# A fused decoder layer on one core: three cross score products and the first layer norm ahead of the last attention bursts, and the second batch's projection, layer norm and transposes in two halves

## The edit

Batch 0's projection and residual stand earlier in group 6, its inverse deviation on GpSimd two key tiles earlier, its normalization ahead of the routing constants. Three cross score products instead of two stand within the last group, and their maxima, differences and sums are put around its output on DVE. The second batch's projection, residual, layer norm and transposes work on tiles 4 and 5 and then 6 and 7, in banks of their own. Five filler products on PE (`WARM_NORM`) go. Waits follow the three parts.

```diff
-WARM_NORM = 5
+PARTS = (range(0, QT), range(QT, QT + 2), range(QT + 2, NT))
...
-        PREP_BANK = (0, 6)
+        ATTN_T_BANK = (0, 6, 3)
+        X1_BANK = (1, 7, 6)
+        XN2_T_BANK = (0, 6, 6)
...
+            st_d(0)
+            o_copy(NG - 1)
+            st_d(1)
+            for p in (1, 2):
+                act.wait_ge(s["attn_tr"], p + 1)
+                act.wait_ge(s["x1_mm"], 1)
+                copy(attn_t[:, in_batch(p)], bank(ATTN_T_BANK[p])[:, in_batch(p)]).then_inc(s["attn_t_ready"], 1)
+            act.wait_ge(s["centred_mm"], 1)
+            copy(centred[:], bank(2)[:, 0:E]).then_inc(s["centred_ready"], 1)
             x2_added = [(x2_copy, t) for t in ADDED]
-            for step in range(2, NT + 5):
+            for step in range(3, NT + 5):
                 for fn, lag in ((st_d, 2), (x2_copy, 4), (st_e, 3), (st_f, 4), (norm3, 5)):
                     if (step, fn) == (NT + 3, norm3):
                         one_hots()
-                    if 0 <= step - lag < NT and (fn, step - lag) not in x2_added:
+                    if 0 <= step - lag < NT and (fn, step - lag) not in x2_added and (step, fn) != (3, st_d):
                         fn(step - lag)
-                if step == 2:
-                    act.wait_ge(s["attn_tr"], 2)
-                    act.wait_ge(s["x1_mm"], 1)
-                    copy(attn_t[:], bank(PREP_BANK[1])).then_inc(s["attn_t_ready"], 1)
-                    act.wait_ge(s["centred_mm"], 1)
-                    copy(centred[:], bank(2)[:, 0:E]).then_inc(s["centred_ready"], 1)
-                if step == QT:
-                    act.wait_ge(s["xn2_tr"], 2)
-                    copy(xn2_t[:, 1, :], bank(PREP_BANK[1])).then_inc(s["xn2_t_ready"], 1)
+                if step in (QT, QT + 1):
+                    p = step - QT + 1
+                    act.wait_ge(s["xn2_tr"], p + 1)
+                    copy(xn2_t[:, 1, in_batch(p)], bank(XN2_T_BANK[p])[:, in_batch(p)]).then_inc(s["xn2_t_ready"], 1)
...
-                    if (i, kt) == (NG - 2, 3):
-                        inv_std(1, 0)
+                    if (i, kt) == (NG - 2, 1):
+                        inv_std(1, 0, QT)
...
-                if step == 3:
-                    inv_std(1, 1)
+                if step in (4, 5):
+                    inv_std(1, PARTS[step - 3].start, PARTS[step - 3].stop)
...
-            def x1_add(b):
-                dve.wait_ge(s["x1_mm"], b + 1)
+            def x1_add(p):
+                dve.wait_ge(s["x1_mm"], p + 1)
                 dve.wait_ge(s["xb_ready"], 1)
-                tiles = slice(b * QT, (b + 1) * QT)
-                v.tensor_tensor(x1[:, tiles, :], bank(PREP_BANK[b] + 1).rearrange("p (t d) -> p t d", t=QT),
+                tiles = slice(PARTS[p].start, PARTS[p].stop)
+                v.tensor_tensor(x1[:, tiles, :],
+                                bank(X1_BANK[p])[:, in_batch(p)].rearrange("p (t d) -> p t d", d=D),
                                 xb[:, tiles, :], ALU.add).then_inc(s["x1_ready"], 1)
 
-            def ln2_sums(b):
-                dve.wait_ge(s["x1_ready"], b + 1)
-                for t in range(b * QT, (b + 1) * QT):
+            def ln2(p):
+                dve.wait_ge(s["x1_ready"], p + 1)
+                for t in PARTS[p]:
                     v.bn_stats(stat[:, 1, t, :], x1[:, t, :]).then_inc(s["ln2_sums"], 1)
-
-            def ln2_stats(b):
-                for t in range(b * QT, (b + 1) * QT):
+                for t in PARTS[p]:
                     dve.wait_ge(s["ln2_sums"], t + 1)
                     v.bn_aggr(mv[:, 1, t, :], stat[:, 1, t, :]).then_inc(s["ln2_stats"], 1)
 
-            def norm2(b):
-                dve.wait_ge(s["rstd2"], b + 1)
-                dve.wait_ge(s["ln2_stats"], QT * (b + 1))
-                if b >= 1:
-                    dve.wait_ge(s["xn2_tr"], b)
-                for t in range(b * QT, (b + 1) * QT):
+            def norm2(p):
+                dve.wait_ge(s["rstd2"], p + 1)
+                dve.wait_ge(s["ln2_stats"], PARTS[p].stop)
+                if p >= 1:
+                    dve.wait_ge(s["xn2_tr"], 1)
+                for t in PARTS[p]:
                     v.tensor_scalar(xn2[:, t % QT, :], x1[:, t, :], mv[:, 1, t, 0:1], rstd[:, 1, t:t + 1],
                                     ALU.subtract, ALU.mult).then_inc(s["xn2_ready"], 1)
 
...
                 if i == NG - 2:
                     v.tensor_scalar(centre[:], ident, -1.0 / D, None, ALU.add).then_inc(s["centre_ready"], 1)
                     dve.wait_ge(s["attn_tr"], 1)
-                    v.tensor_copy(attn_t[:], bank(PREP_BANK[0])).then_inc(s["attn_t_ready"], 1)
+                    v.tensor_copy(attn_t[:], bank(ATTN_T_BANK[0])).then_inc(s["attn_t_ready"], 1)
                 if i == NG - 1:
                     dve.wait_ge(s["xn2_tr"], 1)
-                    v.tensor_copy(xn2_t[:, 0, :], bank(PREP_BANK[0])).then_inc(s["xn2_t_ready"], 1)
+                    v.tensor_copy(xn2_t[:, 0, :], bank(XN2_T_BANK[0])).then_inc(s["xn2_t_ready"], 1)
+                if i == NG - 2:
+                    x1_add(0)
                 if i >= 1:
                     attn_out(i - 1)
                 if i + 2 < NG:
                     maxima(i + 2, O_AT, UNITS)
                     max_parts(i + 2)
                 if i == NG - 2:
-                    x1_add(0)
-                    ln2_sums(0)
-                    ln2_stats(0)
+                    ln2(0)
+                    norm2(0)
                     routing_consts()
-                    norm2(0)
...
             xmax(0)
             xsub(0)
+            xmax(1)
+            xsub(1)
+            xsum(0)
+            xinv(0)
             attn_out(NG - 1)
+            xmax(2)
+            xsum(1)
+            xinv(1)
+            x1_add(1)
+            ln2(1)
+            x1_add(2)
+            xsub(2)
+            norm2(1)
+            xsum(2)
+            xinv(2)
+            xmax(3)
+            ln2(2)
+            ln3_sums(0)
+            ln3_stats(0)
 
             def step_work(step):
                 for fn, lag in ((xsub, 2), (xmax, 1), (x2_add, 4), (xsum, 2), (ln3_sums, 4), (xinv, 2), (ln3_stats, 4)):
-                    if 0 <= step - lag < NT and (step, fn) != (2, xsub):
+                    if 0 <= step - lag < NT:
                         fn(step - lag)
                     if (step, fn) == (NT + 1, xinv):
                         xp_half(NT - 1)
                         choose(0, 0, TA)
-                    if (step, fn) == (3, xmax):
-                        x1_add(1)
-                        ln2_sums(1)
-                        ln2_stats(1)
-                    if (step, fn) == (4, xmax):
-                        norm2(1)
+                    if (step, fn) == (QT + 1, xmax):
+                        norm2(2)
...
-            def attn_transposes(b):
-                pe.wait_ge(s["attn_ready"], GPB * (b + 1))
-                if b == 0:
+            def attn_transposes(p):
+                pe.wait_ge(s["attn_ready"], NG if p else GPB)
+                if p == 0:
                     pe.wait_ge(s["unit_read"], UNITS * NG)
-                for t in range(QT):
-                    last = nc.tensor.transpose(bank(PREP_BANK[b])[:, t * P:(t + 1) * P],
-                                               attn[:, b * QT + t].rearrange("p h d -> p (h d)"), ident)
+                if p == 2:
+                    pe.wait_ge(s["exp_done"], KU * NG)
+                for t in PARTS[p]:
+                    last = nc.tensor.transpose(bank(ATTN_T_BANK[p])[:, (t % QT) * P:(t % QT + 1) * P],
+                                               attn[:, t].rearrange("p h d -> p (h d)"), ident)
                 last.then_inc(s["attn_tr"], 1)
 
-            def project(b):
+            def project(p):
                 pe.wait_ge(s["proj_in"], 16)
-                pe.wait_ge(s["attn_t_ready"], b + 1)
-                for t in range(QT):
-                    last = mm(bank(PREP_BANK[b] + 1)[:, t * P:(t + 1) * P], attn_t[:, t * P:(t + 1) * P], w_proj_sb[:])
+                pe.wait_ge(s["attn_t_ready"], p + 1)
+                for t in PARTS[p]:
+                    cols = slice((t % QT) * P, (t % QT + 1) * P)
+                    last = mm(bank(X1_BANK[p])[:, cols], attn_t[:, cols], w_proj_sb[:])
                 last.then_inc(s["x1_mm"], 1)
 
-            def xn2_transposes(b):
-                for t in range(QT):
-                    pe.wait_ge(s["xn2_ready"], b * QT + t + 1)
-                    last = nc.tensor.transpose(bank(PREP_BANK[b])[:, t * P:(t + 1) * P], xn2[:, t, :], ident)
+            def xn2_transposes(p):
+                if p == 1:
+                    pe.wait_ge(s["x1_ready"], len(PARTS))
+                if p == 2:
+                    pe.wait_ge(s["xn2_t_ready"], p)
+                for t in PARTS[p]:
+                    pe.wait_ge(s["xn2_ready"], t + 1)
+                    last = nc.tensor.transpose(bank(XN2_T_BANK[p])[:, (t % QT) * P:(t % QT + 1) * P],
```

(57 more changed lines are left out.)

## What the kernel has to compute

```python
x = x + attn(layernorm(x), W_attn, b_attn, W_proj, b_proj)      # 16 heads of 8, causal
x = x + xattn(layernorm(x), ctx, Wq, Wk, Wv, Wo, bo)            # 16 heads of 64, 32 keys
x = x + ffn(layernorm(x), router_w, gate_w, up_w, down_w)       # argmax of 8 experts, 352 wide
# attn: a = softmax(mask(q @ k.T / sqrt(8))) @ v;  return a @ W_proj + b_proj
# xattn: softmax(q @ k.T * 64**-0.5) @ v @ Wo + bo
```

## Where the time went without the edit

| | before |
|---|---|
| time, median of 3 | 178.13 us (178.12 to 179.08) |
| profiled execution: time, span | 178.0 us, 176.3 us |
| PE, DVE, ACT, POOL busy | 157.8, 133.6, 110.1, 90.6 us |
| DVE busy in 95 to 100, 100 to 105, 105 to 110, 110 to 115, 115 to 120 us | 2.81, 2.20, 4.60, 4.97, 4.00 us |
| PE busy in the same | 4.18, 4.95, 4.32, 4.18, 4.79 us |
| granted PE clock, 70 to 130 us; 134 to 138 us | 1.00; 0.61 |
| chain that ended last, by engine | PE 73%, DVE 10%, issue 5%, ACT 4%, POOL 3% |

### One profiled run, no edit

The page is one execution under the profiler, slowest core; times in us unless marked ns, Lnnn a source line. Parts: engine busy times, 40 slices in busy tenths (PEclk is TensorE's granted clock), DMA queues, the critical chain, the costliest instruction groups (busy, mean ns, idle before and its releaser), DMA issues.

```text
span 176.3 us, 4438 instructions
## 1 busy us (share of the span) xinstructions
PE 157.8 (89%) x1432; PEld 87.2 (49%) x1434; DVE 133.6 (76%) x531; ACT 110.1 (62%) x218; POOL 90.6 (51%) x186
## 2 busy tenths in 40 slices
PE   6699798999999999999989889899988878999950
PEld 2275376633353544444452437677884635456530
DVE  1866589898989889898827549979878667999820
ACT  3163666295849495867686744366769775887620
POOL 7275052755354444444447522578845047777642
PEclk9999999999999999999999999999998899999995
DMA  4998472620414232300000059911101113331100
GB/s 121 254 282 281 113 191 83 217 56 18 124 47 96 55 81 65 75 2 2 6 2 0 4 176 408 379 50 65 61 30 33 60 30 93 91 103 41 45 22 13
DMA packets 12627, 17.06 MB, mean 97 GB/s; under 512 B 1858, under 2 KB 9924, under 8 KB 12604
## 3 DMA queue, kind: packets, MB, share of 16 engines
q1 hardware_dynamic: 11404, 14.82, 28.1%
q0 software_dynamic: 800, 1.84, 3.5%
q10 hardware_dynamic: 400, 0.12, 0.4%
HBM read 12.97 MB, written 3.80 MB: 95 GB/s over the span
## 4 chain that ended last, share of the span: by engine, by line
PE 73%; DVE 10%; issue 5%; ACT 4%; POOL 3%; DMA 2%; DVEq 1%; ACTq 0%; POOLq 0%
PE ps L1212 62%; DVE scored L840 4%; PE ps L1382 3%; PE ps L1541 2%; DMA x_sb<-in_x 2%; ACT probs L492 1%; POOL xp L733 1%; PE ps L1651 1%; PE ps L1340 1%; PE ps L1674 1%; PE ps L1224 1%; ACT xp_t L399 1%; ACT xn_t L399 1%; PE ps L1676 1%; PE ps L1437 1%
## 5 line engine op out<-in xcount | busy, mean ns | idle before, releaser
L840 DVE CUSTOM_DVE_ANT_0 scored<-ps,late_keys 128x512 bf16<-128x512 f32 (+3 forms) x128 | 55.4, 487 | 4.5 <-PE ps L1212 3.7
L492 ACT ACTIVATE probs<-ps 128x1024 f32<-128x1024 f32 (+3 forms) x64 | 42.2, 707 | 18.2 <-PE ps L1212 17.8
L1212 PE MATMUL ps<-qk_sb 72*128 72x384 bf16 (+7 forms) x256 | 46.9, 301 | 1.9 <-ACT probs L492 0.7
L713 POOL TENSOR_SCALAR_AFFINE_SELECT probs<-probs 128x256 f32<-128x256 f32 x64 | 25.8, 409 | 33.7 <-ACT probs L492 32.9
L1212 PEld LDWEIGHTS ps<-qk_sb 74*128 74x128 bf16 (+1 forms) x256 | 19.8, 98 | 25.1 <-ACT probs L492 8.5
L1212 PE MATMUL ps<-probs,vg 128*32 128x512 f32 (+3 forms) x256 | 23.9, 444 | 0.7 <-ACT o_sb L399 0.5
L749 POOL DMA_INDIRECT probs<-rows_dram,token_at x10 | 11.2, 1116 | 10.3 <-DVE token_at L1188 7.5
L1178 DVE COPY qk_sb<-qk_sb 128x704 f32 x26 | 13.2, 555 | 2.0 <-issue 1.9
L1212 PE MATMUL ps<-qk_sb,routed_t 128*32 128x352 f32 (+1 forms) x160 | 13.6, 460 | 0.4 <-ACT routed_t L399 0.2
L755 POOL DMA_INDIRECT out<-probs,token_at x10 | 10.7, 1075 | 5.7 <-DVE probs L1157 3.6
L733 POOL TENSOR_TENSOR xp<-xe,xs_sum 128x512 f32<-128x512 f32 (+1 forms) x8 | 8.2, 1024 | 7.7 <-DVE xs_sum L965 7.6
(11 more groups left out here) (192 smaller groups left out, 290.0 us busy)
## 6 DMA issues: line engine op xcount, KB each, us to landing
qk_sb<-in_gate_up SPq DMA_DIRECT2D x1, 2816.0 KB, 10.3
qk_sb<-q_parts_dram SPq DMA_DIRECT2D x21, 96.0 KB
qk_sb<-k_parts_dram SPq DMA_DIRECT2D x21, 96.0 KB
qk_sb<-in_down SPq DMA_DIRECT2D x1, 1536.0 KB, 13.7
k_parts_dram<-part SPq DMA_DIRECT2D x4, 256.0 KB, 2.6
rows_dram<-row SPq DMA_DIRECT2D x8, 128.0 KB
q_parts_dram<-part SPq DMA_DIRECT2D x6, 128.0 KB, 2.5
x_sb<-in_x SPq DMA_DIRECT2D x2, 256.0 KB, 4.6
```

The costliest lines, as they stand in the source:

```text
L492: nc.scalar.activation(probs[:, kt, 2 * pair:2 * pair + 2, kt * P:T], ps[:, bk:bk + 2, kt * P:T], ACT.Exp, scale=float(DH) ** -0.5).then_i ...
L713: nc.gpsimd.affine_select(out=blk, in_=blk, compare_op=ALU.is_ge, fill=0.0, base=0, pattern=[[0, 2], [1, P]], channel_multiplier=-1)\
L840: read = v.tensor_tensor_reduce(out=scored[:, u % 3, keys], in0=bank(unit_bank(i, u))[:, keys], in1=late_keys[:, T - w:T], scale=1.0, scal ...
L1212: return nc.tensor.matmul(o, lhs, rhs, start=start, stop=stop)
```

## Timing with the edit

The kernel now needs 2.4% more time.

The changed kernel takes 182.49 us (median of 4, 181.65 to 184.02) where the kernel before takes 178.56 us (median of 4, 178.12 to 179.08): a ratio of 1.0241, with a 95% interval of 1.0196 to 1.0286. It is 3.9 us slower. Its profiled execution took 181.84 us with a span of 180.1 us, 3.8 us over that of before.

A forecast was written before the change was run, and what follows sets the result against it. It took DVE, the fullest engine in the cross attention, and its idle time between 100 and 117 us to count; 1.0 - 0.7 - 0.6 gave a 0.3 us loss, near no change: 178.3 us, range 176.4 to 179.8.

The forecast's parts named there:

- The wait itself: GpSimd, group 6: key tile 2's masks wait for DVE's statistics, end near 96.2 us; the weighted product slips by 2.0 us.
- slips by nearly as much, 1.9 us: End of the last attention group: comes 1.9 us later, nearly the 2.0 us slip of the weighted product.
- The third score product: PE, last attention group: one more cross score product costs 0.9 us ahead of the last output.
- The sum on DVE: DVE at 116 us: 1.0 - 0.7 - 0.6, a loss of 0.3 us, near no change.
- 1.0 us won ahead of tile 4's cross maximum: DVE, cross attention: the two halves remove the 1.00 us idle gap, as only two tiles stand before tile 4.
- 0.7 us of normalization still owed: DVE at 116 us: half of the 1.42 us normalization is still to be done, 0.7 us in the sum.
- a wait of 0.6 us for the late projection: DVE, cross attention: by 116 us it owes a wait of about 0.6 us for the late projection.
- The idea behind the rest of the change: DVE, cross attention: early scores fill part of the 2.49 us gap, halves remove 1.00 us; about 1.5 us gained.
- A chance of 0.23: Whole kernel: the chance given to a time slower by over 1%.

## Review

### Why the prediction was wrong

The prediction was no change (178.3 us, 176.4 to 179.8) and the change costs 3.9 us, 182.49 for 178.56. The main cause is one moved instruction on GpSimd, the inverse deviation of the first batch ahead of the masks of key tile 2 of the last group but one: it makes PE wait, and the wait makes PE slow. With that move undone and all else of the change kept, the kernel took 177.48 us, 0.9963 of the kernel before; with that move alone, in the kernel before, 184.08 us.

- **The wait itself was foreseen.** The prediction let the masks end near 96.2 us and the product behind them slip by 2.0 us; they ended at 96.28, and the product slipped by 2.20 us (96.33 for 94.13). GpSimd was idle for 2.25 us for DVE's statistics, and then took 1.00 us from the start of the inverse deviation's longer instruction, a power on 128x4 elements, to that of the next one. The Trainium skill, in "Perfetto Trace Analysis", GPSIMD Engine Instruction, advises timing GpSimd by the spacing of starts rather than by the reported spans; in this trace both say nearly the same for this instruction (a span of 1.05 us, a spacing of 1.00).
- **The failed step: the end of the last attention group "slips by nearly as much, 1.9 us".** By the transposes of the last attention output on PE, it slipped by 4.66 us (109.21 for 104.55). The prediction priced the products behind the wait by rows at the full clock. PE had been idle for 2.40 us, and its granted clock then fell to 0.50 until the slice from 104 us; eight products of 128x512 took 1.94 us for 1.07. With the same wait filled by ten products on zeros, the clock stayed at 1.00, the last transposes came at 106.64 us, a slip of 2.09 us, and the kernel took 179.60 us. So the 1.9 us was right for the wait, and the term of the clock, 2.56 us, was missing altogether. The Trainium skill, in "TensorE: Matmul & The Clock Gate", Part 1, says that the gate that follows TensorE's activity has two states, 1.2 GHz when it is idle and 2.4 GHz when it is busy. By that rule a wait put in front of PE can have a second price in the work that follows; the slices of this trace agree, at 1.00 up to 97 us, 0.77 in the one in which the clock fell, 0.50 from 98 to 104, 0.81 in the one in which it rose, and 1.00 behind it. The prediction had no term and no rival for it.
- **The third score product was to cost PE 0.9 us ahead of the last output.** From the product that waits for the masks to the last transposes, PE needed 10.42 us before, with two score products of the cross attention, and with three 10.43 us with the wait filled and 10.69 us with the move undone: it cost 0.3 us at most. PE had been idle for 0.87 us of that stretch before, and was idle for 0.41 and 0.35 us in these two.
- **The sum on DVE: 1.0 us won ahead of tile 4's cross maximum, 0.7 us of normalization still owed and a wait of 0.6 us for the late projection, a loss of 0.3 us.** Without the clock's term, in the kernel with the wait filled, the router's first logit maximum came 1.23 us later than before, so the sum was off by 0.9 us. The gap of 1.00 us ahead of tile 4's maximum did not close but shrank to 0.57 us (0.56 in the changed kernel). And the prediction missed that GpSimd, in order again, takes tile 0's third norm ahead of the inverse deviation of tiles 6 and 7: DVE stood for 0.75 us. With those two turned around on top of the undone move, that wait was gone, the router's first logit maximum came 0.72 us earlier, and the median was 176.86 us for 177.48, with intervals that overlap. The late projection cost 0.33 us of idle DVE, not 0.6.
- **The idea behind the rest of the change was right, its size was not.** The prediction let early scores and the two halves give about 1.5 us if nothing stood against them. With the move undone, DVE's idle 2.49 us ahead of the first cross maximum was 0.50 us, with another 0.65 us ahead of the second, and the kernel gained 0.83 us at the maximum of the logits. A chance of 0.23 was given to a loss of over 1%, but no mechanism was named for a time above the range.

The sum at the logit maximum, by the traces: 2.06 us for the wait, 2.56 us for the low clock, and 0.83 us gained by everything else, which is 3.79 us, and the spans differ by 3.8 us. The shares hold to some 0.2 us, by which the traces differ already ahead of the change. What is shown is that filling the idle time keeps the clock up; how much idle time, and how much work around it, it takes to bring the clock down, is not settled by these runs.

### What to carry to other kernels

A small instruction moved ahead of others on an in-order engine is to be priced by what waits behind it: here 1.3 us of GpSimd's work, and DVE's statistics before it, stood ahead of the masks that PE needed, and with its result some 0.7 us later (its power starts at 95.02 us and not at 94.34) the kernel took 177.48 us for 182.49. Before letting PE wait for about two microseconds in a dense stretch, price the clock as well: read the granted clock behind any comparable gap, and put the work behind it at the lower clock into the sum: here some 7 us at half the clock cost 2.56 us. When such a wait can't be taken away, products on zeros, in a bank that nobody reads at that time, can recover the clock's part, here 2.56 us of 4.62.

### What the runs showed that was not expected

- 2.40 us of idle PE cost more in what followed (2.56 us, over some 7 us at half the clock) than in themselves (2.06 us). With 3.18 us of idle PE, in the kernel before with the move alone, the low clock came at once (0.52 from 97 to 99 us) and the same work behind the wait took 12.25 us for 10.42. Gaps of 0.33 and 0.41 us in the same stretch of the kernel before left it at 1.00.
- At half the clock, the work did not take twice its time: eight weighted products of 128x512 went from 1.07 to 1.94 us, and the way from the waiting product to the last transposes grew only from 10.43 to 12.88 us, the clock having been low for some 7 us of it.
- A second spell of low clock stands later, outside the change, in some executions and not in others: 0.50 from 136 to 138 us in the kernel before, 0.52 from 140 to 142 in the changed one, 0.50 from 138 to 140 with the wait filled, and none with the move undone in its profiled execution. It lies behind the maximum of the logits by which the kernels are compared above. Single times go with it: of 19 executions of the kernel before, the eight whose mean granted clock was 0.994 or more have a median of 177.89 us, the eleven at 0.986 or less one of 178.81 us; with the move undone it is 176.87 us for four and 177.69 us for six at 0.988 or less. Only the profiled ones show where the clock was low, and no run takes this spell away by itself, so that it costs the 0.8 to 0.9 us is not shown.
